# Two recurrent layers on one core: the second layer 12 steps behind the first, its inputs eight steps at a time, and matmuls added in the last steps

### What is the reference?

```python
def first_step(prev_h, prev_c, xw_t):          # xw_t = x_t @ Wx + b
    a = xw_t + prev_h @ Wh
    i, f, o = sigmoid(a[:, :H]), sigmoid(a[:, H:2*H]), sigmoid(a[:, 2*H:3*H])
    next_c = f * prev_c + i * tanh(a[:, 3*H:])
    return o * tanh(next_c), next_c
x = x + first_layer(x)
def second_step(h, x_t):
    fused = sigmoid(concatenate([x_t, h]) @ w_W + w_b)
    hidden, output = split(fused, 2)
    memory = x_t @ wx_W + wx_b + hidden * (h @ wh_W + wh_b)
    return output * h + (1 - output) * tanh(memory)
out = x + second_layer(x)
```

### Which lines change?

The second layer runs 12 steps behind the first, so there are 524 slots where there were 520. Its input products cover eight steps in one matmul (128 columns), where they covered four (64 columns): 24 matmuls per eight steps instead of 48. GpSimd scales x by 64 in place, VectorE writes the first layer's output already scaled, and GpSimd scales a chunk back ahead of the store. The shares of the input products lie in other slots, and some of TensorE's waits are gone. In the slots that hold the second layer alone, TensorE does 32 further matmuls whose sums nobody reads.

```diff
-    LAG = CH
+    LAG = CH + HC
...
+            def x_scale(c):
+                pool.tensor_scalar_mul(chunk(c), chunk(c), VS).then_inc(x_up, 1)
...
-                    high(c, x1_scaled, x1_part, c % 2, x1_up, x1_hi, x1_split)
+                    pool.tensor_copy(x1_part(c % X1RING, 0), batches(c)).then_inc(x1_hi, 1)
...
+                if 0 <= n + 1 < CHUNKS:
+                    pool.wait_ge(x1_split, n + 2)
+                    pool.tensor_scalar_mul(chunk(n + 1), chunk(n + 1), 1 / VS).then_inc(x1_down, 1)
...
-                    V.tensor_tensor(h0_all[:, i0, :], o_gate[:, :], t_cell[:, :], ALU.mult).then_inc(h0_whole, 1)
+                    V.scalar_tensor_tensor(out=h0_all[:, i0, :], in0=o_gate[:, :], scalar=VS, in1=t_cell[:, :],
+                                           op0=ALU.mult, op1=ALU.mult).then_inc(h0_whole, 1)
...
-            def second_inputs(piece, lo, hi):
+            def second_inputs(c, lo, hi):
...
-                    o, values = sums[par][:, tt:tt + HC, j], x1_parts[:, piece % 2, :, k]
+                    o, values = sums[par][:, :, j], inputs[:, :, k]
...
-                if c < FULL:
+                if c <= FULL:
                     if tt == 0:
+                        if not l0:
+                            pe.wait_ge(h0_high, t)
                         biases_i_hid(other)
-                        biases_f_o(other)
+                        biases_mem(other)
+                    if tt == 1:
+                        second_inputs(c - 1, 0, 5)
                     if tt == 2:
                         biases_g_out(other)
+                        second_inputs(c - 1, 8, 12)
                     if tt == 3:
-                        biases_mem(other)
...
-                if tt in (2, 3) and 0 <= late < CHUNKS:
-
-                    if l0:
-                        pe.wait_ge(z_g_ready, t + 1)
...
+                if c + 1 < FULL:
+                    if tt == 4:
+                        biases_f_o(other)
+                        first_inputs(c + 1, 24, 28)
...
-                    if l0:
+                    if l0 and par1 == par:
                         pe.wait_ge(i_ready, t + 1)
...
+                if not l0 and u < STEPS - 1:
+                    for sums, tiles in ((s_f, F), (s_o, O), (s_f, F), (s_o, O)):
+                        recurrent(sums[1], 1, tiles, "wh0", h0_parts)
...
-                if tt in (1, 2, 3) and 0 <= late < CHUNKS:
-
-                    pe.wait_ge(z_hid_ready, u + 1)
```

More of the change, by code:

```diff
@@ L59, in recurrent_layers @@
         cond = sb("cond", [P, S])
-        XRING = 8
+        XRING, X1RING = 8, 4
         x_parts = sb("x_parts", [P, XRING, HC, K, PART, B], F16)
-        x1_parts = sb("x1_parts", [P, 2, HC, K, B, PART], F16)
-        x_scaled = sb("x_scaled", [P, CHUNK])
-        x1_scaled = sb("x1_scaled", [P, CHUNK])
+        x1_parts = sb("x1_parts", [P, X1RING, HC, K, B, PART], F16)
         h0_parts = sb("h0_parts", [P, K, PART, B], F16)
@@ L137, in recurrent_layers @@
         x_up, x_hi, x_split = sem("x_up"), sem("x_hi"), sem("x_split")
-        x1_sum, x1_up, x1_hi, x1_split = sem("x1_sum"), sem("x1_up"), sem("x1_hi"), sem("x1_split")
+        x1_sum, x1_hi, x1_split, x1_down = sem("x1_sum"), sem("x1_hi"), sem("x1_split"), sem("x1_down")
         out_ready = sem("out_ready")
@@ L206, in x1_part, with batches @@
                 return x1_parts[:, par, :, :, :, q].rearrange("p t k b -> p (t k) b")
[L208 to L219, removed]
+            def batches(c):
+                return chunk(c).rearrange("p (n b) -> p n b", b=B)
             def calm(t):
@@ L225, in calm, with x_parts_of @@
                     pool.wait_ge(z_out_ready, min(t - LAG + 1, STEPS))
[L227 to L236, removed]
+            def x_scale(c):
+                pool.tensor_scalar_mul(chunk(c), chunk(c), VS).then_inc(x_up, 1)
+            def x_parts_of(c):
+                pool.wait_ge(x_up, c + 1)
+                pool.tensor_copy(x_part(c % XRING, 0), batches(c)).then_inc(x_hi, 1)
+                pool.wait_ge(x_hi, c + 1)
+                pool.tensor_tensor(x_part(c % XRING, 1), batches(c), x_part(c % XRING, 0), ALU.subtract).then_inc(x_split, 1)
+            AHEAD, LATE = 6, LAG // HC
             pool.wait_ge(dma_x0, 16)
             for c in range(AHEAD):
-                x_high(c)
-                x_low(c)
-            for c in range(CHUNKS + 2):
+                x_scale(c)
+                x_parts_of(c)
+            for c in range(CHUNKS + LATE):
                 if (c + AHEAD) * HC == FIRST:
@@ L250, in _ @@
                     pool.wait_ge(x1_sum, c + 1)
-                    high(c, x1_scaled, x1_part, c % 2, x1_up, x1_hi, x1_split)
+                    pool.tensor_copy(x1_part(c % X1RING, 0), batches(c)).then_inc(x1_hi, 1)
                     calm(t + 1)
                     pool.wait_ge(x1_hi, c + 1)
[L254 to L259, removed]
-                    calm(t + 3)
-                    first = ((c - 2) * HC + LAG) % RING
-                    pool.tensor_tensor(chunk(c - 2).rearrange("p (t s) -> p t s", t=HC), h1_all[:, first:first + HC, :, 1],
-                                       chunk(c - 2).rearrange("p (t s) -> p t s", t=HC), ALU.add).then_inc(out_ready, 1)
+                    pool.tensor_tensor(x1_part(c % X1RING, 1), batches(c), x1_part(c % X1RING, 0), ALU.subtract).then_inc(x1_split, 1)
+                if c + AHEAD < CHUNKS:
+                    x_scale(c + AHEAD)
+                    calm(t + 2)
+                    x_parts_of(c + AHEAD)
+                n = c - LATE
+                if 0 <= n:
+                    pool.wait_ge(h1_whole, (n + 1) * HC)
+                    calm(t + 3)
+                    pool.wait_ge(x1_down, n + 1)
+                    first = (n * HC + LAG) % RING
+                    pool.tensor_tensor(chunk(n).rearrange("p (t s) -> p t s", t=HC), h1_all[:, first:first + HC, :, 1],
+                                       chunk(n).rearrange("p (t s) -> p t s", t=HC), ALU.add).then_inc(out_ready, 1)
+                if 0 <= n + 1 < CHUNKS:
+                    pool.wait_ge(x1_split, n + 2)
+                    pool.tensor_scalar_mul(chunk(n + 1), chunk(n + 1), 1 / VS).then_inc(x1_down, 1)
         @block.scalar
@@ L386, in slot @@
                 par = c % 2
+                par1, uu = u // CH % 2, u % CH
                 l0, l1 = t < STEPS, 0 <= u
@@ L415, in slot @@
                     dve.wait_ge(hid_summed, u + 1)
-                    add_parts(z_hid, s_hid[par][:, tt], z_hid_ready)
+                    add_parts(z_hid, s_hid[par1][:, uu], z_hid_ready)
                 if l0:
@@ L425, in slot @@
                         dve.wait_ge(out_ready, (u + 1) // HC - 1)
-                    V.tensor_tensor(h0_all[:, i0, :], o_gate[:, :], t_cell[:, :], ALU.mult).then_inc(h0_whole, 1)
+                    V.scalar_tensor_tensor(out=h0_all[:, i0, :], in0=o_gate[:, :], scalar=VS, in1=t_cell[:, :],
+                                           op0=ALU.mult, op1=ALU.mult).then_inc(h0_whole, 1)
                 if l1:
                     dve.wait_ge(out_summed, u + 1)
-                    add_parts(z_out, s_out[par][:, tt], z_out_ready)
+                    add_parts(z_out, s_out[par1][:, uu], z_out_ready)
                 if l0:
                     dve.wait_ge(h0_whole, t + 1)
-                    V.scalar_tensor_tensor(out=h_part(h0_parts, 1), in0=halves(h0_all[:, i0, :]), scalar=VS,
-                                           in1=h_part(h0_parts, 0), op0=ALU.mult, op1=ALU.subtract).then_inc(h0_ready, 1)
+                    V.tensor_tensor(h_part(h0_parts, 1), halves(h0_all[:, i0, :]), h_part(h0_parts, 0),
+                                    ALU.subtract).then_inc(h0_ready, 1)
                 if l1:
                     dve.wait_ge(mem_terms, 2 * u + 2)
-                    V.tensor_tensor_scan(out=mem[:, :], data0=hid_fours[:, :], data1=terms_of(par, tt),
+                    V.tensor_tensor_scan(out=mem[:, :], data0=hid_fours[:, :], data1=terms_of(par1, uu),
                                          initial=0.0, op0=ALU.mult, op1=ALU.add).then_inc(mem_ready, 1)
@@ L480, in first_inputs @@
                 values = x_parts[:, at:at + CH // HC].rearrange("p c t k q b -> p (c t) k q b")
-                if lo == (0 if c == 0 else 2 * PER):
+                if lo == 0:
                     pe.wait_ge(x_split, (c + 1) * CH // HC)
@@ L493, in first_inputs @@
                     mm(sums[par][:, :, j], tile("wx0", q, k, tiles[j]), values[:, :, k])
-            def second_inputs(piece, lo, hi):
-                if not 0 <= piece < CHUNKS:
+            def second_inputs(c, lo, hi):
+                if not 0 <= c < FULL:
                     return
-                u = piece * HC
-                par, tt = (u + LAG) // CH % 2, u % CH
+                par = c % 2
+                at = c * CH // HC % X1RING
+                inputs = x1_parts[:, at:at + CH // HC].rearrange("p c t k b q -> p (c t) k b q")
                 if lo == 0:
```

(60 more changed lines are left out.)

### Where does the old version spend its time?

The page is one execution under the profiler, slowest core; times in us unless marked ns, Lnnn a source line. Parts: engine busy times, 40 slices in busy tenths (PEclk is TensorE's granted clock), DMA queues, the critical chain, the costliest instruction groups (busy, mean ns, idle before and its releaser), DMA issues.

```text
span 1194.5 us, 91398 instructions
## 1 busy us (share of the span) xinstructions
PE 1165.7 (98%) x38660; PEld 1137.8 (95%) x38660; DVE 1002.4 (84%) x7723; ACT 770.8 (65%) x4109; POOL 320.5 (27%) x1037
## 2 busy tenths in 40 slices
PE   6999999999999999999999999999999999999995
PEld 5999999999999999999999999999999999999995
DVE  7888888888888888888888888888888888888885
ACT  4666666666666666666666666666666666666663
POOL 4222232232222222222222222222222222222210
PEclk8899999999999999999999999999999999999996
DMA  6000000000000000000000000000000000000000
GB/s 266 4 10 9 10 5 9 10 9 9 10 5 9 9 10 9 5 9 9 10 9 9 5 9 10 9 10 5 10 9 9 10 9 5 10 9 9 10 10 7
DMA packets 6089, 17.93 MB, mean 15 GB/s; under 512 B 784, under 2 KB 4912, under 8 KB 5296
## 3 DMA queue, kind: packets, MB, share of 16 engines
q1 hardware_dynamic: 5472, 12.06, 2.7%
q10 hardware_dynamic: 208, 0.02, 0.0%
HBM read 7.89 MB, written 4.19 MB: 10 GB/s over the span
## 4 chain that ended last, share of the span: by engine, by line
PE 97%; DVE 1%; issue 1%; ACT 0%; DMA 0%; ACTq 0%; POOLq 0%; DVEq 0%
PE b_i_hid L451 32%; PE b_f_o L451 27%; PE b_g_out L451 23%; PE b_mem L451 14%; DMA bias<-biases 0%; DVE mem L436 0%; DVE h_all L369 0%; ACT mix_pairs L308 0%; DVE h_parts L375 0%; DVE h_parts L379 0%; DVE h_parts L419 0%; DVE z_o L324 0%; ACT o_gate L298 0%; ACT t_cell L300 0%; DVE z_f L324 0%
## 5 line engine op out<-in xcount | busy, mean ns | idle before, releaser
L451 PE MATMUL b_i_hid<-h_parts,wh_parts 128*128 128x16 f16 (+2 forms) x12288 | 543.3, 172 | 12.4 <-DVE h_parts L379 9.0
L451 PEld LDWEIGHTS b_i_hid<-h_parts,wh_parts 128*128 128x128 f16 x12288 | 419.8, 96 | 26.8 <-DVE h_parts L379 10.9
L451 PE MATMUL b_f_o<-h_parts,wh_parts 128*128 128x32 f16 (+1 forms) x8192 | 375.4, 177 | 1.4 <-issue 0.7
L451 PE MATMUL b_g_out<-h_parts,wh_parts 128*128 128x32 f16 (+1 forms) x8192 | 360.6, 176 | 0.4
L451 PEld LDWEIGHTS b_g_out<-h_parts,wh_parts 128*128 128x128 f16 x8192 | 278.1, 96 | 1.1 <-issue 0.8
L451 PEld LDWEIGHTS b_f_o<-h_parts,wh_parts 128*128 128x128 f16 x8192 | 274.0, 96 | 4.9 <-issue 2.2
L451 PE MATMUL b_mem<-h_parts,wh_parts 128*128 128x32 f16 (+1 forms) x4096 | 201.5, 191 | 1.6 <-issue 1.3
L324 DVE TENSOR_REDUCE z_hid<-b_i_hid 128x16 f32<-128x32 f32 x512 | 97.9, 191 | 123.3 <-PE b_i_hid L451 123.3
L303 ACT ACTIVATE hid_fours<-z_hid 128x16 f32<-128x16 f32 x512 | 118.7, 232 | 117.4 <-DVE z_hid L324 117.0
L291 ACT ACTIVATE f_gate<-z_f 128x16 f32<-128x16 f32 x512 | 110.6, 216 | 119.5 <-DVE z_f L324 119.0
L298 ACT ACTIVATE o_gate<-z_o 128x16 f32<-128x16 f32 x512 | 110.5, 216 | 103.1 <-DVE z_o L324 101.2
(11 more groups left out here) (56 smaller groups left out, 2024.1 us busy)
## 6 DMA issues: line engine op xcount, KB each, us to landing
out<-xs SPq DMA_DIRECT2D x32, 128.0 KB, 2.0
xs<-x SPq DMA_DIRECT2D x1, 3840.0 KB, 19.8
stage<-wx SPq DMA_DIRECT2D x1, 1024.0 KB, 5.3
stage<-wh SPq DMA_DIRECT2D x1, 1024.0 KB, 7.2
stage<-wx SPq DMA_DIRECT2D x1, 768.0 KB, 8.6
stage<-wh SPq DMA_DIRECT2D x1, 768.0 KB, 10.0
xs<-x SPq DMA_DIRECT2D x1, 256.0 KB, 3.0
bias<-biases ACTq DMA_DIRECT2D x2, 8.0 KB, 4.7
```

The lines of the kernel that those rows point to most:

```text
L451: return nc.tensor.matmul(o, w, rhs, start=start, stop=True, skip_group_check=True)
```

### What were the times without the change?

| | us |
|---|---|
| median of 3 runs | 1200.91 (1199.4 to 1203.73) |
| the profiled execution's own time | 1196.26 |
| its span in the trace | 1194.5 |
| TensorE matmul busy | 1165.7 (98%), 38660 matmuls |
| VectorE busy | 1002.4 (84%) |
| ScalarE busy | 770.8 (65%) |
| GpSimd busy | 320.5 (27%) |

### What happened to the run time?

The kernel now needs 1.2% less time.

The kernel takes 1187.52 us, median of 4 runs (1186.86 to 1188.71), beside 1201.2 us for the kernel before (1199.4 to 1203.73, 4 runs): a ratio of 0.9879, 95% interval 0.9856 to 0.9903, so 13.7 us (1.2%) less. The forecast was 1194.

What follows compares the result with a forecast made beforehand. The prediction took TensorE to bound the kernel while both layers run. Fewer matmuls saved 7 us, dropped waits and earlier inputs 7 us, the ends cost 7 us: -14 + 7 = -7 us, giving 1194 us, range 1179 to 1209.

Steps and rivals of the forecast that it cites:

- TensorE bounds the kernel with a slot of 2.26 us: While both layers run, TensorE was said to set the pace: busy 498 of 500 us, 2.26 us per slot.
- No saving on TensorE can shorten a slot by much over 0.08 us, for the first layer's chain lies close behind: With both layers running: the first layer's chain of gates alone takes 2.18 us a slot, limiting savings to about 0.08 us.
- 7 us from 48 matmuls of 64 columns against 24 of 128, and 7 us as an estimate for dropped waits: Slots with both layers: 1.44 less 1.32 us per eight steps saves 7 us; dropped waits, earlier inputs 0.015 us a slot.
- The ends cost 7 us: Slots holding one layer alone: twelve second-layer slots take 26.2 us where eight took 18.7, less 0.3 us, so 7 us more.
- its 2.18 us: Second layer's lone slots: 2.18 us just before the clock fell, expected for all twelve as added matmuls keep the clock higher.
- The saved matmuls turn into waiting: Rival: first layer's chain already holds the slot, four more end slots cost 2.36 us each; about 1209 us; slower given 0.3.

### Why was the forecast half of the gain?

The main cause of the gain: while both layers run, the change issues 24 matmuls fewer per eight steps, 1536 in all, so TensorE hardly ever runs short of its own instructions. Before, TensorE stopped in bouts at the seams between blocks of its program (127.2 matmuls with their weight loads, 16.4 KB) until the next block had come, and 42 of 480 steps took over 2.34 us where the median took 2.23, together 10.7 us, of which 10.1 us lie in 40 steps with such a stop; after, one did, by 0.2 us over the median. With only the number of matmuls put back (each of the second layer's input matmuls split into two of 64 columns, all else as after the change) the kernel took 1196.06 us where it took 1187.3 to 1187.5 without and the kernel before took 1198.76 on the same chip; 28 long steps came back, and about 8.7 of 11.4 us were gone. With 24 matmuls per eight steps left out of the kernel before, in its old order, the long steps fell to 4 and the time to 1185.33 us, though this also took 0.7 us of TensorE's time out of every eight steps. Time alone does not bring the stops: with one bias matmul done a second time, 0.11 us more per eight steps, the kernel took 1192.53 us and no step was over 2.34 us.

- "TensorE bounds the kernel with a slot of 2.26 us", a slot being one step of each layer: half right. 2.26 us was a mean. The median slot was 2.23 us before and after; the mean lay above it by the stops and by slots of 2.25 to 2.34 us that sit at fixed steps of each eight. The length of each slot, in place of matmuls counted over 500 us, shows the two kinds.
- "No saving on TensorE can shorten a slot by much over 0.08 us, for the first layer's chain lies close behind": right as a bound. The mean fell by 0.034 us, to 2.230. But the slot did not come near the 2.18 us of the first layer alone: with 24 matmuls and 0.7 us of TensorE's time per eight steps taken out of the kernel before, its median stayed 2.23.
- "7 us from 48 matmuls of 64 columns against 24 of 128, and 7 us as an estimate for dropped waits": this step failed. It priced the matmuls taken away by TensorE's time alone, and put the waits for instructions, which their number decides, at nothing. The prices in the stream were right (55 ns and 28 to 30 ns), but at 28 ns the saving is 0.02 us per eight steps and not 0.12, and when the matmuls were split again the slots without a stop stayed at 2.23 us. In place of 14 us the slots gave 17 in the traces: the mean slot's fall of 0.034 us over 512 steps (first to last step of the first layer: 1156.9 us before, 1139.8 after), of which the stops are some 10. Set against the median times it must be more: 13.7 us and the 9 us that the ends cost make some 23, worked out and not seen, since the profiled execution of the kernel before, 1196.26 us, was one of its quicker ones.
- "The ends cost 7 us": mis-sized by about 2. From the first layer's last step to the end it took 23.8 us before and 32.8 after. What failed is that the added matmuls keep the higher clock: the granted clock changed between 0.5 and 1.0 there (0.55 to 0.86 in windows of 5 us), and only three of the twelve lone slots took about 2.2 us, the others 2.3 to 2.4, 2.31 in the mean. With the added matmuls taken out the kernel took 1187.33 us, the same. The forecast also read its 2.18 us wrongly, as that of a slot ahead of the clock's fall. The row, from 1173.73 to 1175.91 us of the kernel before, lies behind it, as a window of the kernel before shows below; that the slots at full clock after the change took 2.16 to 2.2 us too is luck.

```profile
1174.00:1175.00 1.00, 0.55 (x20) 0.44 (x17) 0.75 (x4) 0.48 (x3) 0.32 (x1) 0.50 0.00 0
```

- "The saved matmuls turn into waiting", the way to the other side: it did not come about. The median slot is indeed held at 2.23 us, but the stops lay above that, and without them the time fell.

The forecast of 1194 us came nearer than its sum deserves: a gain of 14 us stood for one of 17 to 23 that came another way, and 7 us at the ends for 9.

How much of the rest is the new order is not settled. In the profiled kernel before, 184 slots of 2.25 to 2.34 us held another 6.2 us, 162 of them at the same three steps of each eight; 121 such slots were left when only matmuls were taken out of it, 116 of them at two of these steps, and 12 in the new order with the old number of matmuls. That points to the order of the input products and the waits, some 4 to 6 us, but neither was tried by itself. Nor do the runs show why a block comes late, what starts a bout of stops and what ends it.

### What carries over to other kernels?

In a fully unrolled stream of small matmuls the number of instructions is a resource of its own: look at how the same step varies in length through the trace, not at its mean, and where an engine stops amid like instructions with "issue" as the releaser, count instructions from stop to stop and look at the instruction queue. If the counts are multiples of one block, merge matmuls into wider ones even where their time in the stream hardly falls. Look too at when the queue's packets land against the stops, where the trace dates them. Then price the ends by the clock that the rows show there, since a pipeline that lags by four more steps pays for them in full.

### What was not expected of the hardware?

- In the kernel before, a stop at a block's seam made its slot 0.1 to 0.8 us longer, and the stops come in bouts: from 340 to 368 us the kernel before stopped at nearly every block, seven blocks in 28.05 us, 4.0 us each, where its stream wants a block every 3.76 us (127.2 matmuls at 75.5 per slot of 2.23 us). After the change it wants one every 3.9 us.
- 48 instructions in about 1210 per eight steps, 4%, went with the fall from 42 long slots to one, and put back in the new order brought 28.
- Kernels with stops scatter more from run to run: 1193.21 to 1203.18 us before, 1193.05 to 1198.2 with the halves, against 1.3 to 2.2 us for the four others, which have fewer runs each.
- 32 further matmuls of 32 columns in each lone slot did not hold the granted clock at 1.0 (2.4 GHz): it fell to 0.5 (1.2 GHz) and rose again three times from 1151 us on; without them it lay at 0.50 throughout.
